# Attention: order of scores and finished sums, key positions turned round by 64, order of the key tiles

## The diff under test

Key positions are turned round by 64: position p holds key p - 64, modulo 1024. The band of query tile L then lies in the key tiles L and L + 1 (modulo 8), 200 keys from the start of tile L on, and a slab is 128x4x256. The parts of the keys are written to DRAM at the turned place, with the last 64 keys of KR's set written to the first 64 places of KL's set too; the tokens of the values are turned in the same way in their projection. The tile order of the turned scores takes tiles with and without a band in turn. Within a beat the scores now come ahead of the finished sums, in the order of the S buffers and in the programs of TensorE and VectorE.

```diff
@@ -1604,7 +1604,7 @@
 PITCH = BAND + P
 ROW = GROUP * PITCH + 8
 STRIP = 32
-SLAB = 3 * P
+SLAB, SHIFT = 2 * P, LEFT
 
 
 class AttentionWeights:
@@ -1638,9 +1638,10 @@
...
+
     QUERY, KEY, LEFT_KEY, RIGHT_KEY = ((0, 0, 0), (1, 1), (2,)), ((0, 1, 2), (0, 1), (0,)), 1, 2
-    LOADS, DISTANCE_LOADS, SAVES = 4, 6, (6, 3, 3)
+    LOADS, DISTANCE_LOADS, SAVES = 4, 6, (6, 3, 6)
 
     def __init__(self, nc, room, batches, tokens):
         self.Q = room.sb("Q", [P, 2, 2, tokens], BF16)
@@ -1651,15 +1652,17 @@
     def write_parts(self, queue, b, j, parts, done):
 
-        rows = self.parts[b, j].rearrange("q p w -> p q w")
-        at = 0
+        rows, left = (self.parts[b, k].rearrange("q p w -> p q w") for k in (j, self.LEFT_KEY))
+        at, last = 0, self.parts.shape[4] - SHIFT
         for group in (self.QUERY if j == 0 else self.KEY):
             n = len(group)
             if j == 0:
                 for k in range(n):
                     queue.dma_start(rows[:, at + k, :], parts[:, group[0], :]).then_inc(done, 16)
             else:
-                queue.dma_start(rows[:, at:at + n, :], parts[:, 0:n, :]).then_inc(done, 16)
+                queue.dma_start(rows[:, at:at + n, SHIFT:], parts[:, 0:n, 0:last]).then_inc(done, 16)
+                if j == self.RIGHT_KEY:
+                    queue.dma_start(left[:, at:at + n, 0:SHIFT], parts[:, 0:n, last:]).then_inc(done, 16)
             at += n
 
     def load(self, queue, j, y, h, done):
@@ -1667,8 +1670,9 @@
         b, head = y // 4, y % 4 * 4 + h
         dst = (self.Q, self.KL, self.KR)[j]
         row = self.HALF * (h % 2)
-        queue.dma_start(dst[row:row + 6 * HD, y % dst.shape[1], h // 2, :],
-                        self.parts[b, j, :, head * HD:(head + 1) * HD, :]).then_inc(done, 16)
+        first = P if j == self.RIGHT_KEY else 0
+        queue.dma_start(dst[row:row + 6 * HD, y % dst.shape[1], h // 2, first:],
+                        self.parts[b, j, :, head * HD:(head + 1) * HD, first:]).then_inc(done, 16)
 
     def load_distance(self, queue, done):
         for hh in range(2):
@@ -1700,7 +1704,7 @@
 def attention_inputs(nc, XT, ident, ident16, weights, wqk, kb, stacks, V, Vg, slab, nm, skew, skew_bufs, scratch):
 
-    NTOK, HALVES, W = XT.shape[1], 2, 512
+    NTOK, HALVES, W, KT = XT.shape[1], 2, 512, 8
     SC = 1.0 / float(HD) ** 0.5
     with Room(nc, "ai") as room:
         sb, sem = room.sb, room.sem
@@ -1749,8 +1753,8 @@
                 for k in range(4):
                     step(take.step(pool, k))
                 pool.memset(Vg[:, :, :, :, :], 0.0).then_inc(const, 1)
-                pool.memset(slab[:, :, :, 0:LEFT], 0.0).then_inc(const, 1)
-                pool.memset(slab[:, :, :, LEFT + BAND:], 0.0).then_inc(const, 1)
+                pool.memset(slab[:, 0, :, 0:LEFT], 0.0).then_inc(const, 1)
+                pool.memset(slab[:, :, :, P + LEFT:], 0.0).then_inc(const, 1)
                 pool.wait_ge(const, 2)
                 pool.memset(Vg[:, :, :, :, HD:HD + 1], 1.0).then_inc(const, 1)
                 pool.wait_ge(const, 5)
@@ -1782,8 +1786,15 @@
                     if g >= 4:
                         pe.wait_ge(v_ok, g - 3)
                     for t in range(4):
-                        last = pe.matmul(G[:, 4 + g % 4, t * P:(t + 1) * P], XT[:, (4 * g + t) * P:(4 * g + t + 1) * P],
-                                         wv[:, :], start=True, stop=True)
+                        out, tok = G[:, 4 + g % 4, t * P:(t + 1) * P], (4 * g + t) * P
+                        if (4 * g + t) % KT:
+                            last = pe.matmul(out, XT[:, tok - SHIFT:tok - SHIFT + P], wv[:, :], start=True, stop=True)
+                        else:
+                            far = tok + KT * P - SHIFT
+                            pe.matmul(out[0:SHIFT, :], XT[:, far:far + SHIFT], wv[:, :], start=True, stop=True,
+                                      skip_group_check=True)
+                            last = pe.matmul(out[SHIFT:P, :], XT[:, tok:tok + SHIFT], wv[:, :], start=True, stop=True,
+                                             skip_group_check=True)
                     last.then_inc(vproj, 1)
 
             @block.vector
@@ -1833,7 +1844,7 @@
         self.blocks, self.per_batch, self.last = blocks, per_batch, 16 * (blocks + 1) + 11
         self.s_place, self.t_place = {}, {}
         for t in range(self.FIRST, self.last):
-            for key in (self.maxima(t), self.result(t), self.score(t)):
+            for key in (self.maxima(t), self.score(t), self.result(t)):
                 if key is not None:
                     self.s_place[key] = len(self.s_place)
             for key in (*self.turned_scores(t), self.projection(t), self.distance(t)):
@@ -1891,12 +1902,29 @@
     span = range(beats.FIRST, beats.last)
 
     def tile_order(x):
-        return (0, 1, 2, 3, 4, 5, 6, 7) if x % 2 == 0 else (3, 4, 5, 6, 7, 0, 1, 2)
+
+        return (0, 1, 5, 2, 6, 3, 7, 4) if x % 2 == 0 else (4, 5, 1, 6, 2, 7, 3, 0)
+
+    def banded(x, step):
+
+        near = [(qt, (tile_order(x)[step // 4] - (x % 2 * LT + qt)) % KT) for qt in range(LT)]
+        return [(qt, d) for qt, d in near if d <= 1]
 
     def last_banded(n):
 
         x, qt = n // 4, n % 4
-        return ("T", x, 4 * min(qt + 1 + x % 2, 4) + 3)
+        return ("T", x, max(step for step in range(32) if qt in dict(banded(x, step))))
+
+    def valid(n):
+
+        return (LEFT if n % KT == 0 else 0), (P + LEFT if n % KT == KT - 1 else BAND)
+
+    def strips(L):
+
+        lo, hi = valid(L)
+        if L < KT - 1:
+            return [(L * P + lo, L * P + hi, lo)]
+        return [(L * P, L * P + P, 0), (0, LEFT, P)]
 
     with Room(nc, "at") as room:
         sb, sem = room.sb, room.sem
@@ -1955,8 +1983,9 @@
                 def fix(n):
                     pool.wait_ge(band_in[n % 4], 16 * (n // 4 + 1))
-                    at = slab[:, n % NSLAB, :, 2 * P:2 * P + RIGHT]
-                    pool.tensor_tensor(at, at, qe[:, n % NQE, :, NPOS - 1:NPOS].broadcast_to([P, GROUP, RIGHT]),
+                    hi = valid(n)[1]
+                    at = slab[:, n % NSLAB, :, P:hi]
+                    pool.tensor_tensor(at, at, qe[:, n % NQE, :, NPOS - 1:NPOS].broadcast_to([P, GROUP, hi - P]),
                                        ALU.subtract).then_inc(s["slab_ok"], 1)
 
                 def gather(y):
@@ -2017,8 +2046,9 @@
                     if n >= NSLAB:
                         sp.wait_ge(s["t_ok"], t_place[last_banded(n - NSLAB)] + 1)
                     skewed = buf[0:P * (ROW - 1)].rearrange("(p w) -> p w", p=P)[:, 0:GROUP * PITCH]
-                    sp.dma_start(slab[:, n % NSLAB, :, LEFT:LEFT + BAND],
-                                 skewed.rearrange("p (h w) -> p h w", h=GROUP)[:, :, 0:BAND]
+                    lo, hi = valid(n)
+                    sp.dma_start(slab[:, n % NSLAB, :, lo:hi],
+                                 skewed.rearrange("p (h w) -> p h w", h=GROUP)[:, :, lo:hi]
                                  ).then_inc(band_in[n % 4], 16)
                     piece = beats.taken_apart(n)
                     if piece is not None and piece[2] == 4:
@@ -2063,13 +2093,10 @@
                     return both
 
                 def add_band(x, step):
-                    kt = tile_order(x)[step // 4]
-                    for qt in range(LT):
-                        d = kt - (x % 2 * LT + qt) + 1
-                        if 0 <= d <= 2:
-                            at = slab[:, (4 * x + qt) % NSLAB, step % 4, d * P:(d + 1) * P]
-                            last = pe.matmul(T[:, t_place["T", x, step] % 3, qt * P:(qt + 1) * P], at, ident[:, :],
-                                             is_transpose=True, start=False, stop=True, skip_group_check=True)
+                    for qt, d in banded(x, step):
+                        at = slab[:, (4 * x + qt) % NSLAB, step % 4, d * P:(d + 1) * P]
+                        last = pe.matmul(T[:, t_place["T", x, step] % 3, qt * P:(qt + 1) * P], at, ident[:, :],
+                                         is_transpose=True, start=False, stop=True, skip_group_check=True)
                     return last
 
                 for t in span:
@@ -2085,6 +2112,13 @@
                                 last = pe.matmul(S[:, n % 2, tile, qt * P:(qt + 1) * P], nm[:, qt, tile, :],
                                                  ident16[:, :], start=True, stop=True, skip_group_check=True)
                         last.then_inc(s["s_ok"], 1)
+                    if score_key is not None:
+                        x, i, n = score_key[1], score_key[2], s_place[score_key]
+                        if i == 0 and x % 2 == 0:
+                            pe.wait_ge(k_in[x // 2 % 2], 32 * NLOAD * (x // 4 + 1))
+                        if n >= 2:
+                            pe.wait_ge(s["s_done"], n - 1)
+                        score(x, i, S[:, n % 2, :, :]).then_inc(s["s_ok"], 1)
                     if result is not None:
```

(32 more changed lines are left out.)

## The program it belongs to

```python
q, k, v = proj(Wq, bq), proj(Wk, bk), proj(Wv, bv)       # (4, 16, 1024, 8)
attn = jnp.einsum('bhld,bhrd->bhlr', q, k) * scale
dist = jnp.arange(L)[None, :] - jnp.arange(L)[:, None]
dist = jnp.clip(dist, -LEFT, RIGHT) + LEFT               # LEFT 64, RIGHT 8
pos_emb = dist_emb[dist]
rel = jnp.einsum('bhld,lrd->bhlr', q, pos_emb) * scale
attn = jax.nn.softmax(attn + rel, axis=-1)
out = jnp.einsum('bhlr,bhrd->bhld', attn, v)             # then the heads side by side, @ Wo.T + bo
```

## Where the time went without the edit

| what | value |
|---|---|
| median of 3 runs (lowest, highest) | 2402.04 us (2400.44, 2402.22) |
| the profiled execution, own time | 2397.72 us |
| its span | 2396.0 us |
| PE, DVE, ACT, POOL busy, share of the span | 77%, 71%, 54%, 45% |
| maxima of scores (L2219), DVE | x512, 616.3 us, mean 1221 ns |
| band added to scores (L2217), DVE | x320 in all forms, 153.1 us |
| slab tiles turned (L2071), PE | x1408, 224.6 us, mean 286 ns |
| exponentials (L2157), ACT | x1024, 555.5 us, mean 595 ns |
| products with the values (L2143), PE | x2048, 272.7 us |
| maxima put into the queries (L2192), DVE, begin | at 1129.85 us and, 29 blocks on, at 1984.92 us |

### Its profile

How to read it: one execution, slowest core, us unless ns; L and a number is a source line. 1 busy time by engine, 2 the same in 40 slices (tenths; PEclk the granted TensorE clock), 3 DMA queues, 4 the chain that set the end, 5 groups by cost and what they waited for, 6 DMA issues and landing times. The chain is left out here.

```text
span 2396.0 us, 39260 instructions
## 1 busy us (share of the span) xinstructions
PE 1851.9 (77%) x12452; PEld 1084.8 (45%) x12452; DVE 1696.0 (71%) x2332; ACT 1288.3 (54%) x2501; POOL 1085.2 (45%) x1397
## 2 busy tenths in 40 slices
PE   3788888865317999237999899998989988666995
PEld 2466666664204666222333333333333333544774
DVE  3477777786616999659888888888888884442443
ACT  3688888883202333214666666666666666311442
POOL 2488888884274777133332333233322220355442
PEclk9788989986558999668999999999999999678997
DMA  5233333334111111255555455545554441211224
GB/s 205 80 98 96 94 94 94 94 97 170 37 52 33 43 43 42 85 179 161 157 157 157 130 157 157 157 131 157 157 158 137 139 127 33 73 34 51 59 59 133
DMA packets 253057, 258.36 MB, mean 108 GB/s; under 512 B 21913, under 2 KB 201946, under 8 KB 252602
## 3 DMA queue, kind: packets, MB, share of 16 engines
q1 hardware_dynamic: 244218, 238.03, 33.2%
q0 software_dynamic: 8640, 17.84, 2.2%
HBM read 151.76 MB, written 104.04 MB: 107 GB/s over the span
## 5 line engine op out<-in xcount | busy, mean ns | idle before, releaser
L2157 ACT ACTIVATE at_prob<-at_T 128x512 f32<-128x512 f32 x1024 | 555.5, 595 | 317.1 <-PE at_T L2071 224.6
L2219 DVE TENSOR_REDUCE at_part<-at_S 128x2 f32<-128x1024 f32 x512 | 616.3, 1221 | 11.1
L381 POOL TENSOR_TENSOR all_XN<-mb_h,mb_Crep 128x1024 f32<-128x1024 f32 x128 | 301.3, 2366 | 70.7 <-DVE mb_h L578 65.8
L2143 PE MATMUL at_AC<-at_prob,a_Vg 128*32 128x512 f32 x2048 | 272.7, 604 | 0.3 <-ACT at_prob L2157 0.2
L2071 PE MATMUL at_T<-all_ident,a_slab 128*128 128x128 f32 x1408 | 224.6, 286 | 0.0
L2217 DVE TENSOR_TENSOR at_S<-at_S,a_slab 128x400 f32<-128x400 f32 (+4 forms) x320 | 153.1, 478 | 81.7 <-PE at_S L2045 62.5
L2071 PEld LDWEIGHTS at_T<-all_ident,a_slab 128*128 128x128 f32 x1408 | 148.8, 141 | 79.9 <-issue 79.9
L1959 POOL TENSOR_TENSOR a_slab<-a_slab,at_qe 128x32 f32<-128x32 f32 x128 | 31.3, 245 | 328.4 <-DMA a_slab<-skew 324.5
L474 ACT ACTIVATE mb_ub<-mb_uT,mb_BT 128x256 f32<-128x256 f32 x352 | 149.2, 496 | 38.6 <-DVE mb_uT L542 38.6
L2045 PE MATMUL at_S<-a_KL,a_Q 64*128 64x512 bf16 (+3 forms) x768 | 130.8, 337 | 48.0 <-DVE at_Qm L2192 24.2
L703 PE MATMUL mb_Y<-all_ident,all_XN 128*128 128x128 f32 x1024 | 146.5, 296 | 25.5 <-POOL all_XN L381 25.5
(11 more groups left out here) (282 smaller groups left out, 3901.4 us busy)
## 6 DMA issues: line engine op xcount, KB each, us to landing
skew<-at_qe SPq DMA_DIRECT2D x128, 400.0 KB, 3.1
a_slab<-skew SPq DMA_DIRECT2D x128, 400.0 KB, 3.9
mb_Crep<-mamba_bc SPq DMA_DIRECT2D x128, 256.0 KB, 3.3
mb_Brep<-mamba_bc SPq DMA_DIRECT2D x40, 256.0 KB
ffn_rows<-all_zero SPq DMA_DIRECT2D x18, 520.0 KB, 5.6
e_xs<-ffn_rows SPq DMA_DIRECT2D x142, 65.0 KB, 1.8
a_Q<-qk_parts SPq DMA_DIRECT2D x64, 96.0 KB
a_KL<-qk_parts SPq DMA_DIRECT2D x64, 96.0 KB
```

Source lines behind the costliest of these rows:

```text
L381: pool.tensor_tensor(hc[:, t % NK, :, :], h[:, t % NH, :, :], Crep[:, t % NC:t % NC + 1, :].broadcast_to([P, C, W]), ALU.mult).then_inc(s[ ...
L2143: last = pe.matmul(AC[STRIP * h:STRIP * (h + 1), :], Vg[:, x // 2 % 2, kt, h, :], prob[:, (32 * x + 4 * p + h) % NPROB, :], start=(p == 0) ...
L2157: nc.scalar.activation(prob[:, g % NPROB, :], T[:, m % 3, :], ACT.Exp).then_inc(s["t_done"], 1)
L2219: dve.tensor_reduce(part[:, q % 2, half, h:h + 2], S[:, n % 2, :, :], AX, ALU.max, negate=True).then_inc(s["s_done"], 1)
```

## On the chip

The kernel now needs 0.66% less time.

The kernel takes 2385.61 us (median of 4 runs, 2382.08 to 2389.77) against 2402.13 us before (4 runs): a ratio of 0.9934, 95% interval 0.9921 to 0.9947. That is 16.5 us less, where 44 us were predicted; the time itself lies just inside the stated range of 2333 to 2386 us. The profiled execution took 2389.77 us, the slowest of the four, with a span of 2388.0 us.

The account below looks back on a forecast made before the run. In the attention loop, about 900 us, TensorE and VectorE were taken to limit each other in turn. 2402 - 36 (fewer transposes) - 9 (scores first) + 1 (extra copies, value products, later slab freeing) = 2358 us, range 2333 to 2386 us.

Parts of the forecast that it names:

- VectorE's own work stays: Attention loop: the band still meets ten halves per eight query tiles and the 512 maxima stay, so VectorE's work is unchanged.
- the later freeing of slabs: Leaves some three beats of slack; with extra copies of key parts and four added value products, costs a microsecond or two.
- The 9 us counted for putting the scores first: Attention loop: VectorE starts its next band 0.6 us sooner, once per block; half lost elsewhere, so 9 us less.
- Fewer transposes, 36 us: TensorE in the attention loop: 1408 transposes become 1024, worth 42 us, of which some 1.1 us per block shows, 36 us.
- the new tile order counted as a loss: Attention loop: alternating banded and bare key tiles sometimes puts heavy TensorE beats against light VectorE ones, hiding part of 42 us.
- The way to slower: Slabs held until the last key tile, loads and GpSimd's corrections late, blocks stall: about 2420 us; slower by over 0.2%: 0.08.

## Review

### Why the gain was less than half of the forecast

The measured 2385.61 us lies just inside the stated range of 2333 to 2386 us, but the gain was 16.5 us and not 44. TensorE's work fell as forecast, from 1408 transposes to 1024. What failed is the step that VectorE's own work stays, together with the microsecond or two that the sum had for the later freeing of slabs: VectorE was held up, and that took back some 25 us. The 9 us counted for putting the scores first did not come either.

**The main cause.** VectorE's minimum of two halves reads two inputs from SBUF, and it stands still while GpSimd runs an instruction that reads SBUF: 0.16 us became up to 1.68 us. The change moved these instructions on top of each other. With the minimum rewritten to one input, and nothing else, the changed kernel took 2357.85 us, a ratio of 0.983 to the kernel before instead of 0.9934: some 25 us that the hold-ups had taken back. In the kernel before, the same rewrite changed nothing (ratio 0.9999, 0.9988 to 1.0011). The Trainium skill, SBUF — State Buffer, section "Who interferes with whom", states the rule: a VectorE instruction with two SBUF inputs contends with a GpSimd instruction that reads SBUF, while `tensor_reduce` on trn2 never does. This case agrees on both halves (161/163/1683 ns as `tensor_tensor`, 160/161/164 ns as `tensor_reduce`; least, median, most).

**Where the 25 us were lost.** Between the first and the last time that VectorE puts maxima into the queries, the changed kernel took 899.84 us in its profile, with the one-input minimum 874.04 us. The nine blocks in which GpSimd takes keys apart gave up 15.7 us of the difference (2.2 us in the first, 1.6 to 1.8 us in each of the others). Five blocks at a granted clock of 0.94 or 0.95 gave up 7.5 us. Each of these five dips stands behind a minimum that took 1.45 to 1.68 us and let TensorE idle for 1.64 to 1.88 us, and none of them is left in the run with one input. That the late minimum is the whole cause of a dip isn't shown: a sixth, of 1.56 us, let TensorE idle for 1.75 us and had none. Four blocks whose last minimum met a slab's correction of 0.67 us gave up 1.1 us. The last block, at 0.94 without a late minimum ahead of it, gave up 1.5 us. The Trainium skill, TensorE: Matmul & The Clock Gate, section "What's actually happening", has the throttled clock as the default and activity as what releases it, with two levels, 1.2 and 2.4 GHz. The windows of this trace fit that (0.57 of 2.4 GHz over 3.7 us behind the longest gap, 1.00 in blocks without a dip).

**Why it cost next to nothing before.** What counts is which of a block's four minima is held up. The last stands right ahead of the instruction with which VectorE puts the maxima into the queries, and TensorE's next scores wait for that one to end. In the kernel before, the last minimum was held up in 3 of 31 blocks. Where it took 1.21 and 0.58 us, the one-input minimum made the block shorter by 1.05 and 0.41 us, the whole of the hold-up. A block with 1.84 us of minima (0.65 us undisturbed) but an undisturbed last one took 28.64 us with either form. In the changed kernel the last minimum was held up in 14 of 31 blocks, and in all nine in which GpSimd takes keys apart: there these last minima alone account for 11.8 of the 15.7 us. The earlier minima count now as well: in the changed kernel with the finished sums ahead of the scores again, a block with 3.5 us of minima took 30.06 us, and 27.20 us with the one-input minimum, the whole of the hold-up. VectorE has less idle time to absorb one; in a stretch of 850 us it waited 87 us for TensorE before and 60 us after.

**What moved GpSimd onto the minimum.** GpSimd's correction of a slab grew from 245 to 667 ns, and slabs are freed later (the transfer queue waited 284 us instead of 105 us for that between 1110 and 1720 us), so GpSimd's 2.1 us instruction slid from just ahead of the last minimum to on top of it. The changed kernel with its key tiles back in consecutive order, those with a band first, kept the wide correction and freed slabs early (51 us of waits). There the last minimum took 0.37 to 0.38 us in eight of the nine blocks, instead of 1.35 to 1.68 us. So most of the slide went with the new tile order. That order changes TensorE's program too, so the later freeing alone is not shown to be the cause.

**Fewer transposes, 36 us.** Right in kind, too small in size. In blocks that nothing disturbs the changed kernel gained 1.14 and 1.43 us of 28.64 and 29.38 us; with the finished sums ahead of the scores again and the one-input minimum the gain was 1.44 and 1.62 us. The prediction had 1.1 us for fewer transposes, with the new tile order counted as a loss within it. That order was a gain: with bands first the undisturbed blocks took 27.77 and 28.86 us instead of 27.50 and 27.95 us, and the kernel with the one-input minimum 2378.19 us instead of 2357.85 us.

**Scores ahead of the finished sums, 9 us.** Not there, and in the loop wrong in sign. VectorE's waits for finished sums went, but its waits for scores rose instead (49.4 us instead of 28.6 us in a stretch of 850 us, where 23.4 us had been waits for sums), and TensorE got a new wait of 1.03 or 0.33 us per block for the buffer that VectorE still reads. With the finished sums first again, and the one-input minimum in both, the blocks were 0.30 and 0.19 us shorter, and the whole kernel took 2356.46 against 2357.85 us, no difference beyond the spread. Which of these waits lengthens the blocks is open.

**The way to slower.** The prediction feared that slabs held longer would make corrections late and stall each block. The corrections did come later, but from 1110 to 1960 us the trace has no wait of VectorE for a slab; what their lateness did was to shift GpSimd's other work.

That the kernel with the one-input minimum met the forecast of 2358 us to the microsecond is luck in part: it rests on two errors of opposite sign, on the order within a beat and on the order of the tiles.

### What to carry to other kernels

When a change moves work about, list what holds up each engine, in the rows where one instruction's longest time is many times its median: such a hold-up counts as busy time and stands in no list of waits. Then look at where it stands. One right ahead of an instruction that another engine waits for costs its whole length; one in the middle of a block may cost nothing, until the slack behind it is gone. A small VectorE instruction with two SBUF inputs that stands in a chain beside GpSimd work can often be written as a reduction with one input, here for the same 0.16 us. And with buffers that go round in a fixed order, ask for every use that is put forward which use then waits for its buffer.

### What the runs showed of the hardware

The hold-up on VectorE is whole and not a slowing down: the minimum that began at 1190.23 us ended at 1191.60, 0.02 us behind GpSimd's instruction. All 38 minima of the changed kernel that took over 0.2 us had begun while GpSimd ran an instruction, and each ended 11 to 20 ns behind it. Short ones did it too: a correction of 0.67 us and a copy of 0.61 us. With the one-input minimum 37 began inside such an instruction, and none took over 164 ns. Nor were instructions held up that read at most one input from SBUF: 37 band sums of 128x400 began inside a GpSimd instruction, and the longest took 583 ns, as without one; 66 maxima did, and the longest took 1226 ns.

Behind five idle stretches of TensorE of 1.64 to 1.88 us the granted clock fell (0.57 over 3.7 us behind the longest), and these blocks were 1.4 to 1.9 us longer. Idle stretches of 1.75 us in the changed kernel and 1.77 us in the kernel before came without a dip, and one block of the kernel before with the one-input minimum had a dip without a late minimum ahead of it.
